# Ready-made offsets for the steps of a segment-sum kernel: TensorE loads twelve words per six steps, VectorE waits for cleared PSUM

### What does this kernel compute?

```python
h = relu(layernorm(x))
msg = relu(h[src] + edge_attr)
p = msg @ W_fc.T + b_fc
scores = p @ Q.T
alpha = segment_softmax(scores, dst)                  # per head, 4 heads
pooled = segment_sum(alpha[:, h] * p, dst)            # per head
gate = softmax(segment_mean(p, dst) @ Wg.T + bg)
out = x + sigmoid(sum over heads of gate * pooled)
```

### What was edited?

`path` holds two ready-made words for each step, the offset of its tile's rows in `p_keep` and the offset of its place in PSUM, both in elements. TensorE loads the twelve words of six steps and uses them as they are; its loop runs over 12 steps in place of 24. It waits for `spread_ready` once for three steps and no longer for `zeroed`. VectorE's word for a half of `spread` carries two numbers, tiles present and groups cleared, and VectorE waits for both ahead of building the six matrices. The building of the tables at the start changes with it.

```diff
-    TURN = 2 * AHEAD
-    TURNS = STEPS // TURN
+    TURNS = STEPS // AHEAD
+    WORDS = 2 * HALF
+    HALVES = -(-STEPS // HALF)
...
-        path = sb("path", [P, PAIRS], I32)
-        path_of = path[0:1, :]
+        path = sb("path", [P, HALVES, WORDS], I32)
+        path_of = path[0:1, :, :].rearrange("p t w -> p (t w)")
...
-            def steps(s0, n):
+            p_rows = p_keep[:, :, :].rearrange("p t d -> p (t d)")
+
+            def steps(half, s0, k0, n):
                 _, words = nc.values_load_multi_w_load_instructions(
-                    path_of[:, bass.ds(s0 // 2, n // 2)], engines=[mybir.EngineType.PE], min_val=0,
-                    max_val=(1 << 31) - 1, skip_runtime_bounds_check_because=bound_by_shape)
+                    path_of[:, bass.ds(half * WORDS, WORDS)], engines=[mybir.EngineType.PE], min_val=0,
+                    max_val=(RING + STAGE) * T, skip_runtime_bounds_check_because=bound_by_shape)
                 for k in range(n):
-                    word = words[k // 2]
-                    if k % 2 == 0:
-                        pe.wait_ge(zeroed, (word >> 24) & 127)
-                    slot = nc.s_assert_within((word >> (12 * (k % 2))) & 255, 0, RING + STAGE - 1,
+                    if k % 3 == 0:
+                        pe.wait_ge(spread_ready, s0 + k0 + min(k + 3, n))
+                    p_at = nc.s_assert_within(words[k], 0, (RING + STAGE - 1) * T,
                                               skip_runtime_bounds_check_because=bound_by_shape)
-                    place = nc.s_assert_within((word >> (12 * (k % 2) + 8)) & 15, 0, POS - 1,
+                    place = nc.s_assert_within(words[HALF + k], 0, (POS - 1) * T,
                                                skip_runtime_bounds_check_because=bound_by_shape)
-                    if k % 2 == 0:
-                        pe.wait_ge(spread_ready, s0 + k + 2)
-                    nc.tensor.matmul(places[:, bass.ds(place * T, T)], spread[:, k % AHEAD, :], p_keep[:, bass.ds(slot, 1), :],
+                    nc.tensor.matmul(places[:, bass.ds(place, T)], spread[:, k0 + k, :], p_rows[:, bass.ds(p_at, T)],
                                      start=False, stop=True, skip_group_check=True).then_inc(stepped, 1)
...
             with pe.Fori(0, TURNS) as turn:
-                steps(turn * TURN, TURN)
-            steps(TURNS * TURN, STEPS - TURNS * TURN)
+                for h in range(2):
+                    steps(2 * turn + h, turn * AHEAD, h * HALF, HALF)
+            s0 = TURNS * AHEAD
+            steps(2 * TURNS, s0, 0, HALF)
+            steps(2 * TURNS + 1, s0, HALF, STEPS - s0 - HALF)
...
             def need(n):
-                word = dve.value_load(needs_of[:, bass.ds(n, 1)], min_val=1, max_val=TILES)
-                dve.wait_ge(p_ready, word)
+                word = dve.value_load(needs_of[:, bass.ds(n, 1)], min_val=257, max_val=(1 << 15) - 1)
+                dve.wait_ge(p_ready, word & 255)
+                dve.wait_ge(zeroed, word >> 8)
```

More of the change, by code:

```diff
@@ L65, in gnn_layer @@
     HALF = AHEAD // 2
-    TURN = 2 * AHEAD
-    TURNS = STEPS // TURN
+    TURNS = STEPS // AHEAD
     NEEDS = STEPS // HALF
-    PAIRS = STEPS // 2
+    WORDS = 2 * HALF
+    HALVES = -(-STEPS // HALF)
     THREES = -(-(N // (GROUP * P)) // 3)
@@ L72, in gnn_layer @@
     SLOTS = POS // 4
-    assert STEPS % 2 == 0 and STEPS % HALF and HALF % 2 == 0 and STEPS + AHEAD < 1024 and GROUPS < 128 and POS <= 16
+    assert STEPS % HALF and HALF % 3 == 0 and STEPS + AHEAD < 1024 and GROUPS < 128 and POS <= 16
     assert all((j * 683) >> 13 == j // POS for j in range(NODES))
@@ L102, in gnn_layer @@
         ones = sb("ones", [P, P])
-        count_f = sb("count_f", [P, STEPS])
         step_tile = sb("step_tile", [P, STEPS])
@@ L151, in gnn_layer @@
         yout = arena[:, XS * GROUP * D:(XS + YS) * GROUP * D].rearrange("p (s q d) -> p s q d", s=YS, q=GROUP)
-        tail = p_keep[:, RING - 30:RING, :].rearrange("p t d -> p (t d)")
+        tail = p_keep[:, RING - 32:RING, :].rearrange("p t d -> p (t d)")
         o = 0
@@ L165, in gnn_layer @@
         step_node, floor_f, slot_f = (tail[:, o + n * STEPS:o + (n + 1) * STEPS] for n in range(3)); o += 3 * STEPS
+        count_f = tail[:, o:o + STEPS]; o += STEPS
         floor_i = tail[:, o:o + STEPS].bitcast(I32); o += STEPS
@@ L168, in gnn_layer @@
         src_f = tail[:, o:o + TP].rearrange("p (b e) -> p b e", b=BLK); o += TP
-        assert o <= 30 * T, o
-        src_i = p_keep[:, RING - 32, :].rearrange("p (b e) -> p b e", b=BLK).bitcast(I32)
-        dst_i = p_keep[:, RING - 31, :].rearrange("p (b e) -> p b e", b=BLK).bitcast(I32)
+        assert o <= 32 * T, o
+        src_i = p_keep[:, RING - 34, :].rearrange("p (b e) -> p b e", b=BLK).bitcast(I32)
+        dst_i = p_keep[:, RING - 33, :].rearrange("p (b e) -> p b e", b=BLK).bitcast(I32)
         pads_set = sem("pads_set")
@@ L322, in _ @@
             pool.memset(zero[:, :], 0.0).then_inc(const_set, 1)
+            pool.memset(path[0:1, HALVES - 1, :], GROUPS).then_inc(const_set, 1)
             pool.memset(logits[:, TILES - 1:TP, :], 0.0).then_inc(const_set, 1)
@@ L400, in tick @@
                                              bias=eps[:, 0:1]).then_inc(std_done, 1)
-            act.wait_ge(const_set, 7)
+            act.wait_ge(const_set, 8)
             stage1(act, tick)
@@ L506, in _ @@
         def _(pe):
-            pe.wait_ge(const_set, 7)
+            pe.wait_ge(const_set, 8)
             pe.wait_ge(src_f32, 1)
@@ L643, in _ @@
             v = nc.vector
-            dve.wait_ge(const_set, 7)
+            dve.wait_ge(const_set, 8)
             dve.wait_ge(src_in, 48)
@@ L694, in _ @@
             v.tensor_scalar(slot_f, step_tile[:, :], float(RING), -float(RING), ALU.is_ge, ALU.mult)
[L695 to L710, removed]
+            whole = NEEDS * HALF
+            def to_path(w0, values):
+                v.tensor_copy(path[0:1, 0:NEEDS, w0:w0 + HALF], values[0:1, 0:whole].rearrange("p (t w) -> p t w", w=HALF))
+                v.tensor_copy(path[0:1, NEEDS, w0:w0 + STEPS - whole], values[0:1, whole:STEPS])
@@ new lines, in _ @@
+            then(v.tensor_scalar(floor_f, floor_f, float(T), None, ALU.mult))
+            to_path(HALF, floor_f)
+            then(v.tensor_tensor(slot_f, slot_f, step_tile[:, :], ALU.add))
+            then(v.tensor_scalar(floor_f, step_tile[:, :], float(RING + SPILL), float(RING - SPILL), ALU.is_ge, ALU.mult))
+            then(v.tensor_tensor(slot_f, slot_f, floor_f, ALU.add))
+            then(v.tensor_scalar(slot_f, slot_f, float(T), None, ALU.mult))
+            to_path(0, slot_f)
+            need_f, need_i = floor_f[:, 0:NEEDS], floor_i[:, 0:NEEDS]
@@ L712, in _ @@
+            then(v.tensor_copy(need_i, step_node[:, HALF - 1:whole:HALF]))
+            then(v.tensor_scalar(need_i, need_i, 2, None, ALU.arith_shift_right))
+            then(v.tensor_copy(need_f, need_i))
+            then(v.scalar_tensor_tensor(need_f, need_f, 256.0, step_tile[:, HALF - 1:whole:HALF], ALU.mult, ALU.add))
+            v.tensor_scalar(needs_of[:, 0:NEEDS], need_f[0:1], 257.0, None, ALU.add)
             then(v.tensor_tensor(few_f[:, 0:P], bank[:, 2, 0:P], count_f[:, GROUP:GROUP * P + GROUP:GROUP], ALU.add))
@@ L925, in need @@
             def need(n):
-                word = dve.value_load(needs_of[:, bass.ds(n, 1)], min_val=1, max_val=TILES)
-                dve.wait_ge(p_ready, word)
-            with dve.Fori(0, STEPS // AHEAD) as turn:
+                word = dve.value_load(needs_of[:, bass.ds(n, 1)], min_val=257, max_val=(1 << 15) - 1)
+                dve.wait_ge(p_ready, word & 255)
+                dve.wait_ge(zeroed, word >> 8)
+            with dve.Fori(0, TURNS) as turn:
                 for h in range(2):
@@ L932, in _ @@
                     spreads(turn * AHEAD, h * HALF, HALF)
-            s0 = STEPS // AHEAD * AHEAD
-            need(s0 // HALF)
+            s0 = TURNS * AHEAD
+            need(2 * TURNS)
             spreads(s0, 0, HALF)
             dve.wait_ge(p_ready, TILES)
+            dve.wait_ge(zeroed, GROUPS)
             spreads(s0, HALF, STEPS - s0 - HALF)
```

### What does the profiler show before the change?

The page is one execution under the profiler, slowest core; times in us unless marked ns, Lnnn a source line. Parts: engine busy times, 40 slices in busy tenths (PEclk is TensorE's granted clock), DMA queues, the critical chain, the costliest instruction groups (busy, mean ns, idle before and its releaser), DMA issues.

```text
span 857.6 us, 16696 instructions
## 1 busy us (share of the span) xinstructions
PE 643.8 (75%) x2436; PEld 389.9 (45%) x2437; DVE 532.0 (62%) x1877; ACT 387.5 (45%) x645; POOL 433.1 (50%) x358
## 2 busy tenths in 40 slices
PE   4298888888898992000889888888879888888883
PEld 3176655555565661000535443454435543444442
DVE  2888888888788888889444544444443444434440
ACT  0176666666566660002022443445445555545551
POOL 5367667667767720000033445455655656656663
PEclk9689999999999997555798999989998999999997
DMA  5155665565578860000356879888887888879894
GB/s 172 52 163 175 186 187 169 183 182 162 188 249 275 279 192 0 0 0 0 123 167 210 251 250 286 272 241 254 267 269 247 258 271 274 272 252 292 272 295 147
DMA packets 157314, 171.23 MB, mean 200 GB/s; under 512 B 8878, under 2 KB 151044, under 8 KB 157294
## 3 DMA queue, kind: packets, MB, share of 16 engines
q10 hardware_dynamic: 103168, 102.41, 38.2%
q1 hardware_dynamic: 44734, 42.99, 16.0%
q0 software_dynamic: 9392, 25.61, 10.0%
HBM read 111.39 MB, written 59.59 MB: 199 GB/s over the span
## 4 chain that ended last, share of the span: by engine, by line
PE 50%; DVE 14%; issue 13%; POOL 11%; DMA 6%; ACT 2%; DVEq 2%; SPq 1%; POOLq 0%; ACTq 0%
PE bank L623 41%; POOL arena L333 10%; DMA arena<-in_x_dram,idx_slot 6%; PE bank L567 5%; PE bank L558 2%; DVE spread L922 2%; DVE arena L876 2%; PE bank L536 1%; DVE arena L831 1%; DVE arena L836 1%; DVE arena L900 1%; DVEq L922 1%; ACT arena L380 1%; POOL idx_slot L330 1%; ACT arena L442 1%
## 5 line engine op out<-in xcount | busy, mean ns | idle before, releaser
L623 PE MATMUL bank<-p_keep,spread 128*128 x1172 | 373.0, 447 | 63.0 <-DVE spread L922 40.8
L351 POOL TENSOR_TENSOR arena<-arena 128x1024 f32<-128x1024 f32 x96 | 225.1, 2345 | 310.2 <-ACT arena L442 310.2
L922 DVE TENSOR_SCALAR spread<-bank,rel,wgt 128x128 f32<-128x128 f32 x586 | 195.8, 404 | 230.8 <-PE bank L623 227.3
L623 PEld LDWEIGHTS bank<-p_keep,spread 128*128 128x128 f32 x1172 | 201.7, 204 | 234.1 <-issue 221.7
L333 POOL DMA_INDIRECT arena<-in_x_dram,idx_slot x196 | 191.4, 977 | 86.1 <-issue 43.4
L442 ACT ACTIVATE arena<-bank 128x1024 f32<-128x1024 f32 x97 | 99.3, 1023 | 249.0 <-PE bank L623 238.9
L567 PE MATMUL bank<-w_all,arena 128*128 128x264 f32 (+1 forms) x784 | 210.1, 391 | 0.0
L567 PEld LDWEIGHTS bank<-w_all,arena 128*128 128x128 f32 (+1 forms) x784 | 135.4, 193 | 13.7 <-issue 0.3
L558 PE MATMUL bank<-ident,arena 128*128 128x128 f32 x392 | 83.4, 295 | 50.7 <-DVE arena L742 50.2
L389 ACT ACTIVATE arena<-bank 128x256 f32<-128x256 f32 x196 | 74.9, 382 | 100.6 <-PE bank L558 99.5
L380 ACT ACTIVATE arena<-arena,negmr,rstd 128x256 f32<-128x256 f32 x196 | 115.7, 591 | 1.1 <-DVE negmr L781 0.4
(11 more groups left out here) (158 smaller groups left out, 174.9 us busy)
## 6 DMA issues: line engine op xcount, KB each, us to landing
arena<-in_x_dram ACTq DMA_DIRECT2D x97, 512.0 KB, 4.8
out_dram<-arena ACTq DMA_DIRECT2D x97, 512.0 KB, 3.6
arena<-in_edge_attr_dram SPq DMA_DIRECT2D x48, 512.0 KB
p_spill<-p_keep SPq DMA_DIRECT2D x16, 512.0 KB, 3.8
p_keep<-p_spill SPq DMA_DIRECT2D x64, 128.0 KB, 2.8
arena<-in_x_dram,idx_slot POOLq DMA_INDIRECT x196, 3.5
arena<-in_edge_attr_dram SPq DMA_DIRECT2D x1, 384.0 KB
p_keep<-in_L_gnn_W_fc_dram SPq DMA_DIRECT2D x1, 256.0 KB
```

The lines of the kernel that those rows point to most:

```text
L351: pool.tensor_tensor(yout[:, slot, :, :], yout[:, slot, :, :], xin[:, slot, :, :], ALU.add).then_inc(summed, 1)
L623: nc.tensor.matmul(places[:, bass.ds(place * T, T)], spread[:, k % AHEAD, :], p_keep[:, bass.ds(slot, 1), :], start=False, stop=True, skip ...
L922: v.tensor_scalar(spread[:, k, :], bank[:, 7, P:2 * P], rel[:, bass.ds(s0 + k, 1)], wgt[:, bass.ds(s0 + k, 1)], ALU.is_equal, ALU.mult).th ...
```

### How fast was the old version?

| what | value |
|---|---|
| time, median of 3 runs | 859.47 us |
| the profiled execution's own time | 859.41 us |
| its span in the trace | 857.6 us |
| mean granted TensorE clock, share of full speed | 0.902 |
| chain that ended last: PE bank L623 | 41% of the span |
| 600 to 720 us: PE busy, records of L623 | 102.65 us, 324 (two to a step) |
| 600 to 720 us: VectorE, ScalarE, GpSimd busy | 53.83, 60.97, 69.78 us |
| 600 to 720 us: granted clock, DMA share | 0.94, 0.84 |
| 480 to 820 us: PE idle that DVE spread L922 ended | 32.4 us in 16 waits |
| 480 to 820 us: PE idle that ACT bank L415 ended | 4.8 us in 3 waits |

### Faster or slower?

The kernel now needs 12.2% less time.

The kernel after takes 758.82 us (median of ten runs, 750.8 to 762.93), against 861.69 us (858.59 to 863.81) for the kernel before in the same session: a ratio of 0.878, 95% interval 0.8746 to 0.8815, 12% faster. The ratio is taken over the fast runs alone, those within 1.5% of their kernel's fastest, so it is not quite the quotient of the two medians. The profiled execution took 747.66 us, 11 us less than the median.

The account below looks back on a forecast made before the run. TensorE's sequencer was taken to bound the last stage. 105 us added for loads and jumps, 67 saved and 25 hidden gave about +14 us: 873 us forecast, range 840 to 905, with chance 0.61 for slower by over 0.5%.

Parts of the forecast that it names:

- What bounds the stage: Last stage, L623: TensorE's sequencer sets the pace, 0.655 us a step; load and loop jump fill a 2.2 us stop every 24 steps.
- The price of the loads: TensorE's word loads, last stage: 73 more at 1.1 us, 80 us; 24 more jumps, 25 us; 20 to 40 us hidden.
- The pace left to the array: Last stage: PE's own pace stops the gain near 0.53 us a step, leaving 0.10 to 0.13 us, 60 to 75 us.
- The saving: TensorE's steps, last stage: about four register operations of 36 ns and part of the waits removed, 0.15 to 0.18 us a step.
- The strongest way to the other side: Loads inside a turn take 0.85 us, half hidden behind queued matmuls; additions about 50 us, end near 840 us; faster: chance 0.27.
- VectorE's earlier wait for clears: Last stage: VectorE waits for cleared places up to eleven steps ahead of use; a few microseconds lost at most.

### Why was the prediction wrong?

The kernel became 12% faster, 861.69 to 758.82 us, where 873 us was forecast, a little slower. The main cause is the register work of TensorE's sequencer: with three plain register operations and one fused one put back for each step, and nothing else but the table's values scaled to suit, the kernel takes 918.29 us in place of 758.82.

- **What bounds the stage: right.** The forecast said that the sequencer and not the array paces the steps, and that a stall once in 24 steps, put down to VectorE in the profile, is a load of words and a jump. Moving the wait for cleared places from TensorE to VectorE alone gave 815.71 us against 860.18, 44 us for a shift, a mask and a wait in every second step. In all 24 stalls of the trace before, the load ended last, with the matrices ready for 4.5 us or more.
- **The price of the loads: the step that failed.** The forecast charged 73 more loads at 1.1 us and 24 more jumps at about 1 us, 105 us, and gave only 25 us back for hiding: 80 us net. That is near what they cost while the words are still unpacked: with loads for six steps and the shorter loop but packed words the kernel takes 894.46 us, 79 us more than with one load for 24 steps. In the kernel after they add nothing: 97 loads cost some 40 us of stalls (distances of two steps over 0.9 us, less the pace of a step) where 24 cost 47 us. Six steps are handed over in 0.9 us and run for 2.6 us, so a load of 1.5 us nearly fits under them. The forecast priced the two sides apart, each at the old pace, though one decides the other: removing register work frees the time in which the loads hide. Doubling the loads shows the limit: 811.95 us, about half of each second load paid.
- **The pace left to the array: mis-sized.** The forecast took 0.53 us for a step once the sequencer is out of the way, and so 60 to 75 us of gain. The steps run at 0.432 us. From a mean of 0.66 us (the distances under 0.9 us before) to 0.43 us, times 586 steps, that is about 130 us. The 0.53 us came from the projections of the first stage, whose 210.1 us of busy time, divided by 392, are 0.54 us for two records of 264 columns. That was a misreading, as the rows below the list show: the array's pace stood in the trace before. The saving was too small as well: 0.15 to 0.18 us a step came from records of 36 ns, where a plain register operation holds the sequencer for 0.097 us and a fused one for 0.134 us. The granted clock of the stage rose from 0.94 (480 to 820 us before) to 0.99 (440 to 720 us after), most of it at the 2.4 GHz level in both; its part in the gain was not separated.
- **The strongest way to the other side** (loads half hidden, about 840 us) named the mechanism, but kept the step of 0.53 us, and 758.82 us were measured.
- **VectorE's earlier wait for clears: larger than said.** The forecast had a few microseconds at most. In 13 stalls, 23 us, TensorE waited for matrices that VectorE had begun only 0.25 us after a clear of ScalarE's. But with the wait back on TensorE, in aligned loads of 14 words, the time is 786.82 us, so the other place for it, with its longer loads, is no cheaper.

The projections in the trace of the kernel before, one group of four records:

```profile
200.15 1.06 PE L567 MATMUL bank<-w_all,arena 128*128 128x264 f32 x4
```
```profile
L567 PE MATMUL bank<-w_all,arena x4: 386/386/388, 200.1 to 200.8; 128*128 128x264 f32 x4
```

Four records of 0.386 us make 1.06 us, so they start (1.06 - 0.386) / 3 = 0.22 us apart, 0.45 us for two; the busy time holds the end of every fourth record besides. Per column this is the pace at which the steps now run.

Counted by the starts of steps the terms are about -130 us for the pace, -7 us for the loads and +23 us for the clears, against 114 us by which the last stage got shorter in the traces.

What paces the last stage now was not tried: the trace shows the DMA share at 1.04 to 1.07 with up to 366 GB/s, loads that end late, and VectorE waiting for ScalarE's clears.

### What carries over to other kernels?

Price an engine's sequencer and its array apart: when gaps between short matmuls are called "issue", count the register operations between them, price them from the start of one to the start of the next and not by their records, and ask what the sequencer will do with the time once they are gone. A cost that stalls a late sequencer, such as a load of words, is largely hidden for one that is ahead, so terms added at the old pace overstate it; compare the time to issue a batch plus its load with the time the array needs for it. Where a profile names another engine for a wait, compare the time at which that engine was done with the end of the waiting engine's own load. Take an engine's pace from the starts of its records, not from busy time over a count. Keep tables for the sequencer ready-made and aligned.

### What did the runs show of the hardware?

- A plain register operation leaves a record of 36 ns but holds the sequencer for 0.097 us, a fused one 65 and 0.134 us (start to start, kernel before). Four plain and two fused ones make 0.66 us, the measured pace of a step. Four operations put back in each step (three plain, one fused) moved the kernel by 159 us over 586 steps, 0.27 us a step, since steps and loads both lost their cover.
- Two matmul records of a step, 256 columns each, take 0.432 us at a granted clock of 0.98 to 1.00.
- A load of 14 words into TensorE's registers took 1.34 us at the median where it began at a multiple of 16 bytes of its table and 4.82 us where it began 8 bytes past one. With halves set at multiples of 64 bytes in place of 56 the long ones fell to 2.03 us, near the 1.87 us of the others in that run, and the kernel from 894.63 to 786.82 us. Loads of twelve words took 0.84 us at least, of three words 0.76 us at least, and VectorE's load of one word, in the kernel before, 0.31 us at the median.
- The length of a load's record is not its price: in the kernel after the loads are longer than with the register work put back (1.46 and 0.85 us at the median) and cost less, 40 us of stalls (distances of two steps over 0.9 us, less the pace of a step) against some 140.
